# Mixer state updated for two heads at once, a norm moved into the scans, semaphores cleared in the following block

### Which function is being tuned?

```python
# layer 0: x = x + conv_attn_hybrid(group_norm(x))
xm = m(x1) + x1 * s1 + (m(x2) + x2 * s2)      # x2: x1's channels regrouped; m: mamba with 16 states, inner width 256
xm = _ln(xm, gamma, beta)
out = xm @ W_p.T + b_p
# inside m, per token:
h = dA * h + (dt_t * u_t)[..., None] * B_t[:, None, :];  y_t = einsum('bdn,bn->bd', h, C_t)
y = ys + u * D_skip;  return y * silu(z) @ W_out.T
# layer 1 starts with group_norm over 32 groups of the whole image, then a convolution

# layer 3: t = t + mamba3(ln(t)) forwards + mamba3 backwards, 4 heads, head width 64, 64 states, in chunks:
states = einsum('bcln,bclh,bclhp->bchpn', Bc, decay_st, xc)
new = st + carry * dec[:, :, None, None]      # the state handed from chunk to chunk
Y_off = einsum('bcln,bchpn,bclh->bclhp', Cc, prev, exp(Acs))
```

### What was edited?

The clearing of semaphores moves into the SyncE program of the next block. The layer norm, projection and residual of tiles 0 to 6 of layer 0 move into the scan block (`VARIANCE` and `PROJECT` fills, the scaling on GpSimd), with the centring folded into the out-projection's weights; the last tile is finished in a block of its own. The last two products with C and the last gating go to VectorE. In layer 3, B stands between two zero blocks, and one matmul each is made for the even and the odd heads; the state of two heads is updated by one instruction over 128 partitions.

```diff
 class Part:
     def __exit__(self, *exc):
-        if exc[0] is None and self.held:
-            with self.nc.Block() as block:
-                @block.sync
-                def _(sp):
-                    for held in self.held:
-                        sp.sem_clear(held)
+        free_cleared()
+        if self.held:
+            ENDED.append((self.held, self.semaphores))
...
+                clear_ended(sp)          # at the end of the next block's SyncE program
...
 # build_mamba, weights
-                        nc.tensor.transpose(banks[0][:, WOUT_AT + h * CH:WOUT_AT + (h + 1) * CH], wout[:, chunk(h, CH)],
-                                            const.ident[:])
+                        nc.tensor.matmul(banks[0][:, WOUT_AT + h * CH:WOUT_AT + (h + 1) * CH], wout[:, chunk(h, CH)],
+                                         const.center[:], start=True, stop=True)
...
 # build_mamba, TensorE
-                    pe.wait_ge(gated_done, 2 * HALVES * (t + 1))
-                    into_pre(t, "OUT", [(wout_t[:, h, :], gated[v][:, h, :]) for v in range(2) for h in range(HALVES)]
-                             + [(skip_t[:], normed[:, bass.ds(t * TILE + TAPS - 1, TILE)])])
+                    wait_past(pe, pre_drained, FILL[t, "OUT"])
+                    nc.tensor.matmul(pre_ps[:], skip_t[:], normed[...], start=True, stop=False)
+                    for v in range(2):
+                        for h in range(HALVES):
+                            ...   # waits for this half's gating, then matmul(pre_ps, wout_t[:, h, :], gated[v][:, h, :])
+                def variance(t):
+                    pe.wait_ge(squared, t + 1)
+                    into_pre(t, "VARIANCE", [(const.mean[:], square[:])])
+
+                def project(t):
+                    pe.wait_ge(mixed_normed, t + 1)
+                    into_pre(t, "PROJECT", [(const.ident[:], const.x[:, chunk(t)]), (wp_t[:], mixed[:, chunk(t)])])
...
+                nc.tensor.transpose(y_ps[0][:, 0:CH], skip_t[:], const.ident[:]).then_inc(skip_turned, 1)
+                nc.tensor.matmul(y_ps[0][:, CH:CH + 1], const.center[:], out_b[:], start=True, stop=True
+                                 ).then_inc(skip_turned, 1)
                 for n in range(NS):
                     convolve(n, 0)
+                pe.wait_ge(skip_taken, 2)
+                nc.tensor.matmul(y_ps[1][:, 0:CH], turned_skip[:], const.center[:], start=True, stop=True
+                                 ).then_inc(centred, 1)
...
 # build_mamba, ScalarE
                 take(TAKE_AT[0][1], 0)
+                act.wait_ge(centred, 1)
+                nc.scalar.activation(skip_t[:], y_ps[1][:, 0:CH], ACT.Copy).then_inc(centred_taken, 1)
...
+                    nc.scalar.activation(square[:], pre_ps[:], ACT.Square, bias=out_b[:, 0:1]).then_inc(squared, 1)
...
+                    nc.scalar.activation(rstd[:], pre_ps[:], ACT.Ln, bias=const.eps[:, 0:1]).then_inc(pre_drained, 1)
+                    nc.scalar.activation(rstd[:], rstd[:], ACT.Exp, scale=-0.5).then_inc(rstd_done, 1)
...
+                    nc.scalar.activation(const.x[:, chunk(t)], pre_ps[:], ACT.Identity, bias=bp[:, 0:1]
+                                         ).then_inc(pre_drained, 1)
...
 # build_mamba, VectorE, behind the last scan
+                for n in range(NS - SEEN_BY_DVE, NS):          # SEEN_BY_DVE = 2
+                    ...   # seen = state * c_wide
+                for h in range(HALVES):
+                    ...   # gated = y_ps * gate
+                for t in range(NT - 1):
+                    dve.wait_ge(projected_out, t + 1)
+                    norm_groups.take(t)
...
 # build_mamba, GpSimd
+                    if n == NORM_AT and q >= 3 and q % 2:
+                        t = (q - 3) // 2
+                        pool.wait_ge(rstd_done, t + 1)
+                        nc.gpsimd.tensor_tensor(mixed[:, chunk(t)], mixed[:, chunk(t)], rstd[:], ALU.mult
+                                                ).then_inc(mixed_normed, 1)
...
 # layer 1's fill
-            nc.gpsimd.memset(padded[:], 0.0).then_inc(made, 1)
-            nc.gpsimd.memset(strips[:], 0.0).then_inc(made, 1)
+            ...   # only the edges of padded and strips
-            build_layer_norm(nc, const, "ln1", src=mixed, project=project, fill=fill, groups=groups)
+        finish_first_norm(nc, const, mixed, square, rstd, groups, project, fill)   # last tile alone; fill(pool) beside it
...
 # run_ssd, TensorE
-                    wait_past(pe, state_done, HEADS * c)
-                    nc.tensor.matmul(state_ps[:].rearrange("n h p -> n (h p)"),
-                                     b_tok[u % 2][:].rearrange("s d n -> s (d n)"),
-                                     xdd[u % 2][:].rearrange("s h p -> s (h p)"), start=True, stop=True
-                                     ).then_inc(state_new, 1)
+                    wait_past(pe, state_done, HALVES * c)
+                    for odd in range(2):
+                        last = nc.tensor.matmul(state_ps[:, odd::2, :],
+                                                b_tok[u % 2][:, 1 - odd:3 - odd, :].rearrange("s d n -> s (d n)"),
+                                                xdd[u % 2][:, odd::2, :], start=True, stop=True)
+                    last.then_inc(state_new, 1)
...
 # run_ssd, VectorE
-                    nc.vector.tensor_copy(b_tok[u % 2][:], turn_ps[:, 2, 0:NS].unsqueeze(1).to_broadcast([CH, 2, NS])
-                                          ).then_inc(b_tok_done, 1)
+                    nc.vector.tensor_copy(b_tok[u % 2][:, 1, :], turn_ps[:, 2, 0:NS]).then_inc(b_tok_done, 1)
...
-                    for h in range(HEADS):
-                        p, at = h // 2, slice(NS * (h % 2), NS * (h % 2 + 1))
+                    for p in range(HALVES):
-                            nc.vector.scalar_tensor_tensor(out=state[at, p, at], in0=state[at, p, at],
-                                                           scalar=scalar(t, u, DCH)[at, h:h + 1],
-                                                           in1=state_ps[at, h, :], op0=ALU.mult, op1=ALU.add
-                                                           ).then_inc(state_done, 1)
+                            nc.vector.scalar_tensor_tensor(out=state[:, p, :], in0=state[:, p, :],
+                                                           scalar=scalar(t, u, DCH)[:, p:p + 1],
+                                                           in1=state_ps[:, 2 * p:2 * p + 2, :].rearrange("n h p -> n (h p)"),
+                                                           op0=ALU.mult, op1=ALU.add).then_inc(state_done, 1)
```

More of the change, by code:

```diff
@@ L22, with clear_ended, free_cleared @@
 NT = BATCH * TPB
+ENDED, CLEARED = [], []
+def clear_ended(sp):
+    for held, stack in ENDED:
+        for semaphore in held:
+            sp.sem_clear(semaphore)
+        CLEARED.append(stack)
+    ENDED.clear()
+def free_cleared():
+    for stack in CLEARED:
+        stack.close()
+    CLEARED.clear()
 class Part:
     def __init__(self, nc, name):
-        self.nc, self.name, self.stack, self.held = nc, name, ExitStack(), []
+        self.nc, self.name, self.stack, self.semaphores, self.held = nc, name, ExitStack(), ExitStack(), []
     def __enter__(self):
+        free_cleared()
         self.stack.__enter__()
@@ L49, in sem @@
     def sem(self, name):
[L50 removed]
+        held = self.semaphores.enter_context(self.nc.semaphore(f"{self.name}_{name}"))
         self.held.append(held)
@@ L813, in build_mamba @@
                 FILLS.append(((r - 3) // 2, "OUT"))
+            if r >= 4 and r % 2 == 0:
+                FILLS.append(((r - 4) // 2, "VARIANCE"))
+        FILLS += [(0, "PROJECT"), (1, "PROJECT"), (2, "PROJECT"), (NT - 2, "VARIANCE")]
+        FILLS += [(t, "PROJECT") for t in range(3, NT - 1)]
         FILLS.append((NT - 1, "OUT"))
@@ L1042, in step @@
                         finish(q // 2 - 1)
+                    if n == VARIANCE_AT + 1 and q >= 3 and q % 2:
+                        take_variance((q - 3) // 2)
+                    if q == RUNS - 1 and n - 1 in PROJECT_AT:
+                        take_projected(PROJECT_AT.index(n - 1))
                 copy_dtu(0)
@@ L1184, in load_conv, with finish_first_norm, _, layer1 @@
     sp.dma_start(conv.pw_b[:], column(w["b_pw"])).then_inc(conv.loaded, 16)
-def layer1(nc, const, conv, mixed, project):
+def finish_first_norm(nc, const, mixed, square, rstd, groups, project, fill):
+    LAST = chunk(NT - 1)
+    with Part(nc, "ln1") as part:
+        variance = part.ps("variance", [CH, TILE])
+        projected = part.ps("projected", [CH, TILE])
+        var_done, log_done, rstd_done, normed_done, projected_done, added = part.sems(
+            "var_done log_done rstd_done normed_done projected_done added")
+        with nc.Block() as block:
+            @block.sync
+            def _(sp):
+                clear_ended(sp)
+            @block.gpsimd
+            def _(pool):
+                fill(pool)
+            @block.tensor
```

(24 more changed lines are left out.)

123 lines of the change are left out of this document (95 added, 28 removed).

### What does the profiler show before the change?

The page is one execution under the profiler, slowest core; times in us unless marked ns, Lnnn a source line. Parts: engine busy times, 40 slices in busy tenths (PEclk is TensorE's granted clock), DMA queues, the critical chain, the costliest instruction groups (busy, mean ns, idle before and its releaser), DMA issues. The chain is left out here.

```text
span 2172.0 us, 23866 instructions; the slowest of 8 cores (2131.7 to 2172.9 us)
## 1 busy us (share of the span) xinstructions
PE 1866.2 (86%) x6873; PEld 837.8 (39%) x6873; DVE 1636.0 (75%) x2299; ACT 1238.9 (57%) x2365; POOL 1149.0 (53%) x803
## 2 busy tenths in 40 slices
PE   7789898989888987679699999988977788888778
PEld 3233333333333332233244444434544455445334
DVE  4899999999999999557577788876015887888341
ACT  5666666666676766333354455544026788888420
POOL 1799999999999999739200000001102555555310
PEclk9999999999999999999788899998997888899889
DMA  4354444444444444100060000001833233232065
GB/s 100 127 159 169 169 165 159 156 156 156 158 168 165 171 158 156 58 1 0 7 211 1 1 1 1 1 1 59 256 112 93 78 102 103 78 88 88 0 184 147
DMA packets 87824, 225.92 MB, mean 104 GB/s; under 512 B 16678, under 2 KB 43022, under 8 KB 69262
## 3 DMA queue, kind: packets, MB, share of 16 engines
q1 hardware_dynamic: 86170, 224.38, 31.8%
q10 hardware_dynamic: 1524, 0.02, 0.0%
HBM read 222.15 MB, written 2.23 MB: 103 GB/s over the span
## 5 line engine op out<-in xcount | busy, mean ns | idle before, releaser
L1079 DVE TENSOR_TENSOR_SCAN m_state<-m_fade_ps,m_carried,m_driven 128x512 f32<-128x512 f32 x512 | 620.5, 1263 | 21.4 <-ACT m_fade_ps L1008 21.4
L1140 POOL TENSOR_TENSOR m_seen<-m_state,m_c_wide 128x1024 f32<-128x1024 f32 x256 | 599.0, 2362 | 32.6 <-DVE m_state L1079 26.4
L909 PE MATMUL m_y_ps<-m_seen,k_ident 128*128 128x512 f32 x1024 | 494.9, 610 | 44.9 <-POOL m_seen L1140 44.7
L1008 ACT ACTIVATE m_fade_ps<-m_dt,m_decay 128x512 f32<-128x512 f32 x512 | 349.4, 689 | 259.9 <-DVE m_state L1079 259.5
L909 PEld LDWEIGHTS m_y_ps<-m_seen,k_ident 128*128 128x128 f32 x1024 | 186.7, 191 | 328.9 <-issue 207.5
L1517 ACT ACTIVATE at_weight<-at_score_ps,at_below 128x512 f32<-128x512 f32 x256 | 176.0, 688 | 175.4 <-PE at_score_ps L1477 141.2
L1067 DVE TENSOR_TENSOR m_driven<-m_dtu_ps,m_b_wide 128x1024 f32<-128x1024 f32 x192 | 228.9, 1199 | 0.9 <-DVE m_carried L1093 0.9
L223 POOL TENSOR_TENSOR k_x<-k_x,f_raw 128x512 f32<-128x512 f32 x8 | 12.5, 1557 | 386.7 <-DVE f_raw L217 386.7
L1529 DVE TENSOR_TENSOR at_w_low<-at_weight,at_w_high 128x512 f16<-128x512 f32 x256 | 177.3, 693 | 8.8
L1108 POOL TENSOR_TENSOR m_driven<-m_dtu,m_b_wide 128x1024 f32<-128x1024 f32 x64 | 151.0, 2359 | 37.0 <-POOLq L36 37.0
L1527 DVE CAST at_w_high<-at_weight 128x512 f16<-128x512 f32 x256 | 109.2, 427 | 74.1 <-ACT at_weight L1517 57.1
(11 more groups left out here) (458 smaller groups left out, 3247.7 us busy)
## 6 DMA issues: line engine op xcount, KB each, us to landing
m_b_wide<-rows_dram SPq DMA_DIRECT2D x64, 1024.0 KB, 7.3
m_c_wide<-rows_dram SPq DMA_DIRECT2D x64, 1024.0 KB, 6.3
f_ring<-in_L_ffn_weight SPq DMA_DIRECT2D x96, 512.0 KB, 12.1
s_wide<-sf_rows SPq DMA_DIRECT2D x8, 1024.0 KB, 6.4
s_wide<-sb_rows SPq DMA_DIRECT2D x8, 1024.0 KB, 5.8
f_ring<-in_L_ffn_weight SPq DMA_DIRECT2D x32, 256.0 KB, 6.4
s_pairs<-sf_rows SPq DMA_DIRECT2D x16, 256.0 KB, 8.0
s_pairs<-sb_rows SPq DMA_DIRECT2D x16, 256.0 KB, 6.9
```

The lines of the kernel that those rows point to most:

```text
L909: nc.tensor.matmul(y_ps[h][:], const.ident[:], seen[:, n % AHEAD, h, :], start=False, stop=(n == NS - 1)).then_inc(y_done, 1)
L1008: nc.scalar.activation(ring_bank(q, n, h)[:], dt[q % 2][:, h, :], ACT.Exp, scale=decay[:, h, n:n + 1]).then_inc(fade_done, 1)
L1079: nc.vector.tensor_tensor_scan(state[:, n % AHEAD, h, :], ring_bank(q, n, h)[:], driven[:, s % DRIVES, h, :], carried[q % 2][:, h, n:n + 1 ...
L1140: nc.gpsimd.tensor_tensor(seen[:, n % AHEAD, :, :], state[:, n % AHEAD, :, :], c_wide[g % 2][:, s % ROWS, :].unsqueeze(1).to_broadcast([CH ...
```

### How fast was the old version?

| | before |
|---|---|
| time, median of 3 runs | 2153.31 us (2151.05 to 2154.06) |
| profiled execution, its own time | 2174.84 us |
| span of the slowest core in it | 2172.0 us on the page (2172.9 in the trace's views) |
| spans of the 8 cores | 2131.7 to 2172.9 us, granted clock 0.923 to 0.943 |
| PE / DVE / ACT / POOL busy | 1866.2 / 1636.0 / 1238.9 / 1149.0 us |
| scans (L1079) | 512 of 1263 ns, 620.5 us, idle before them 21.4 us |
| product with C (L1140, POOL) | 256 of 2362 ns, 599.0 us |
| first scan starts, last scan ends | 63.4 us, 902.1 us |

### What happened to the run time?

The edit saved 3.8% of the run time.

| | before | after |
|---|---|---|
| time, median | 2152.36 us (2151.05 to 2154.06) | 2070.4 us (2070.3 to 2070.68) |
| span of the slowest core in the profiled execution | 2172.0 us | 2068.9 us |
| granted clock of the cores | 0.923 to 0.943 | 0.939 to 0.957 |
| PE / DVE / ACT / POOL busy | 1866.2 / 1636.0 / 1238.9 / 1149.0 us | 1829.3 / 1581.7 / 1240.6 / 1153.7 us |

The ratio is 0.9619 (95% interval 0.9602 to 0.9636): the kernel is 82 us faster, about twice the 42 us that were forecast, and outside the range.

A forecast was written before the change was run, and what follows sets the result against it. VectorE was taken to set the pace around the scans, with TensorE and ScalarE nearly as busy in the mixer. Terms -24 + 3 + 4 - 3 - 9 - 13 = -42 us, from 2153 to 2111 us; 2092 to 2133 in 8 of 10.

The forecast's parts named there:

- Norm behind the scans: Last scan to layer 1: 24 us less; extra operations inside the scans plus 3; VectorE running dry at their start plus 4.
- the 24 us forecast for the stretch: Last scan to layer 1: of a 47.7 us chain some 24 us stay, two boundaries (about 2.5) included; 24 go.
- the term for the clears: Blocks that only clear semaphores go away at about ten boundaries: minus 3 into the scans, minus 9 elsewhere.
- 3 + 4: Scan block: ScalarE's and GpSimd's extra operations stalling VectorE, plus 3 us; VectorE running dry at the start, plus 4.
- the forecast one: Start of the scans: ScalarE waits for TensorE's centred matrix, next fades come some 5 us later, VectorE runs dry: plus 4.
- Boundaries: About ten boundaries lose their clear-only blocks: minus 3 us at the one into the scans, minus 9 elsewhere.
- Mixer: Bidirectional mixer, layer 3: two updates for four and a shorter copy save VectorE 31 us, of which 13 were counted.
- the discount: Mixer: only 13 of 31 us counted, as TensorE and ScalarE are nearly as busy and VectorE waits 45.6 us before updates.
- What was feared for the mixer: Mixer: the split state matmul costs TensorE 0.3 us per chunk, part of the way to 2160 us.
- The strongest way to slower: GpSimd and ScalarE delay 16 scan runs by 3 us each, split matmul costs 0.3 per chunk: 2160 us; slower 0.02.

### Why the direction was right and the size half of it

**The main cause.** The time falls by 82 us, and the largest single part, 33 us, comes from the mixer, where two state updates of 343 ns take the place of four of 279 ns. With the mixer of before in the new kernel the time was about 2103 us; with the four updates alone put back, and all else of the new mixer kept, it was 2105.3 us, against 2070.4. VectorE's shorter work shows up on TensorE in two places: it waits less, and its matmuls run at a higher clock. Clears in blocks of their own cost 24 to 27 us (2097.5 us by the median, 2094 by the ratio), and the norm outside the scans 15 (2085.6 us). The three add up to 72 to 75 us. The rest of 7 to 10 us is within the intervals of these runs (9 to 14 us each) and isn't attributed.

**Norm behind the scans, forecast -24 + 3 + 4 = -17: close.** The stretch behind the last scan shrank from 50.5 to 25.0 us in the traces, some 20 us of it by the norm (44.7 against 25.0 us with the norm alone put back). The rest, some 5 us, came with the clears: the 24 us forecast for the stretch held two boundaries, and the term for the clears didn't set them apart, so they may stand in the forecast twice. The extra work inside the scans costs 3 to 5.5 us, and most of that is one stall of VectorE at the start of the scans, 4.21 us, where ScalarE waits for the centred weights; 3 + 4 were forecast. The wait is the forecast one, but the kernel before had already lost 2.60 us around there. Net 15 us when undone.

**Boundaries, forecast -3 - 9 = -12: mis-sized, 24 to 27.** The step that failed is the price of a boundary: 3 us were counted for the one into the scans and 1 us for each of some nine others. The idle time of VectorE at the boundary into the scans fell from 3.91 to 0.36 us, as counted. But with the clears put back into blocks of their own there are 13 boundaries at which no engine works, 27.6 us in all (2.1 us each in the mean, 3.8 at two of them), and 3.5 us in all are left with the clears moved. These 24 us are nearly the whole of what the clears cost. How much of a boundary is the meeting of all engines and how much the clears one by one wasn't measured. A second, smaller effect wasn't in the forecast at all. The timeline of the kernel before shows the gap in front of the last expert layer, core 0:

```profile
2099.59 1.07 PE L1883 MATMUL f3x_hidden_ps<-f_ring,f_wide 128*32 128x512 f32 x2 [2.34 <-PEq L36]
```

and its windows show what TensorE does behind it:

```profile
2099.60:2106.00 6.40, 6.40 (x18) 1.65 (x20) 0.00 (x0) 1.43 (x2) 6.40 (x1) 0.54 0.12 12
2106.00:2129.60 23.60, 23.60 (x114) 7.08 (x110) 0.00 (x0) 0.00 (x0) 0.68 (x1) 1.00 1.01 305
```

The kernel after, core 0, waits less and starts at twice the rate:

```profile
2000.05 0.62 PE L2047 MATMUL f3x_hidden_ps<-f_ring,f_wide 128*32 128x512 f32 x2 [0.91 <-PEq L1925]
```

Behind the longer gap the granted clock is 0.54, near the lower of TensorE's two levels, for 6.4 us with 18 matmuls; behind the shorter one it is 1.00 from the start, with 30 matmuls in the same time. The hidden layer's matmuls need 27.1 us instead of 30.0. The fall isn't certain: before, it came on six of the eight cores, and on cores 5 and 6 the clock stayed at 1.00 behind the same 2.34 us; with the clears alone put back it came on four. With the wait of 0.91 us it came on none. The Trainium skill, page "TensorE: Matmul & The Clock Gate", section "Part 1: The HAM clock gate", says that the clock of an idle TensorE is 1.2 GHz; the trace agrees where the clock fell (0.54, against 1.00 behind the shorter wait).

**Mixer, forecast -13 of 31 us of VectorE: mis-sized, 33.** The step that failed is the discount. I argued that TensorE and ScalarE are nearly as busy as VectorE there, that VectorE itself waits 45.6 us before the updates, mostly for TensorE, and that so more than half of the saved time would turn into waiting. In the mean of the eight cores VectorE is busy 49 us less, not 31, and idle 16 us more (60.5 to 76.5 us), so a third turned into waiting and 33 us came off the stretch. What the discount had wrong is TensorE's busy time, which it took for a floor: it fell from 299.2 to 280.4 us, though each chunk has one matmul more, while the mean clock rose from 0.91 to 0.965. TensorE's idle time fell too, from 51.5 to 37.2 us.

- The updates' time was paid nearly in full. With four updates in place of two, VectorE was busy 32.5 us more, the mixer took 30.3 us more and the kernel 32 to 35. With three memsets a chunk that nobody waits for, placed behind the updates, VectorE was busy 14.2 us more, the mixer took 13.1 us more and the kernel 9 to 14. That is about 0.9 us for each us in both runs, so nothing here shows that the place in the chunk matters. Yet not all of VectorE's time has this price: between the whole mixer of before and the new mixer with four updates VectorE is busy 16.8 us less, in the product and the copy, and the mixer is only 5.5 us shorter. Why that part is worth less stays open.
- Most of it shows up in TensorE's matmuls and not in its waits. With the same matmuls, TensorE was busy 280.4 us and idle 37.2 after, 293.3 and 37.4 with the memsets, and 303.6 and 44.3 with the four updates. So 23 of the 30.3 us of the four updates are matmuls that took longer. Over the cores of one kernel the stretch changed by about 2.5 us for each 0.01 of clock, and an estimate from that puts about 14 of the 33 us on the clock. The two estimates, 14 and 23 us, can't be brought together here, since no run moved the clock alone. Which of TensorE's waits lowers the clock isn't shown either. The one ahead of the out-projection doesn't settle it: it is 1.98 us before and 1.47 us after, but also 1.47 with the four updates, and its four matmuls took over 2.9 us in 83 of 128 tiles before, 30 after and 89 with the four updates.
- A product that the diff doesn't touch went from 1118 to 713 ns (12.6 us of VectorE in all). This was my first rival for the main cause and it fell: with four updates the product stayed at 691 ns, and the mixer was as long as before (347.9 against 350.7 us). By that difference it is worth 3 us together with the shorter copy, or 5.5 us against the 353.4 us of the mixer of before in the new kernel.

What was feared for the mixer didn't come: with the split state matmul turned back into one, the time was 2069.7 us, no different.

**Sum, forecast -42, measured -82.** Norm and start came out close to the forecast. The clears were too small by about 12 to 15 us, because the boundaries were more and dearer than counted, and the mixer by 20, because TensorE's busy time, taken as fixed, fell by 19 us.

**The strongest way to slower**, GpSimd and ScalarE delaying every run of scans by 3 us and the split matmul costing 0.3 us per chunk (together up to 2160 us), did not happen: the scans' stretch grew by 2.4 us in all.

### What carries over to other kernels?

Where engines hand work round in a ring, don't price a saving by the engines' busy shares: here VectorE was idle for a quarter of the mixer, and still each us of work added to it cost about 0.9 us in two runs, while other work on it cost less. Don't take the busy time of TensorE for a floor while its mean clock is below 1.00. Look at the granted clock in the few microseconds behind each of its waits; a gap of 2.34 us cost 2.9 us more in the matmuls that followed, on the cores on which the clock fell. Measure the busy time that added work really brings: 28 us of short memsets, added up one by one, made VectorE busy 14 us more. A boundary with a block whose only content is clearing semaphores cost 1.1 to 3.8 us, and with the clears in the next block's SyncE program under 0.6 us.

### What did the runs show of the hardware that was not expected?

- The start order of two engines, by some 30 ns, decided which of two instructions was held up. In one chunk before, GpSimd's 128x256 scaling (621 ns) started 0.03 us ahead of VectorE's 128x512 product with both operands in SBUF, and the product took 1.12 us. After, with the copy of B ahead of it 66 ns shorter (282 to 216 ns), VectorE started 0.03 us ahead: its product took 0.69 us, and GpSimd's scaling 1.12 in that chunk, 851 ns in the mean. Over all cores GpSimd was first in 248 of 256 such chunks before, and VectorE in 240 after. In the eight in which GpSimd was first after, the product took 1128 ns again. The Trainium skill, page "SBUF — State Buffer", section "Who interferes with whom", says that a VectorE instruction with two inputs in SBUF contends with a GpSimd instruction that reads SBUF, and that the order of issue decides which of them is blocked; the trace agrees (1118 and 621 ns before, 713 and 851 ns after).
- The same wait of 2.34 us at a boundary was followed by matmuls at 0.54 for 6.4 us on six cores and at 1.00 on the other two. Inside a tile of the mixer the clock also fell to 0.51, with no wait longer than 1.98 us around it.
- The same program, on cores side by side in one execution, ran its mixer in 335.7 us at a clock of 0.95 and in 356.1 us at 0.87. With a wait of 1.47 us ahead of them, the out-projection's matmuls took 1.96 us in one kernel and 3.47 us on a core of another, so the wait just ahead doesn't settle the clock by itself.
- The product of the states with C, 128x1024, takes about 1.2 us on VectorE and 2.36 us on GpSimd; behind the last scan VectorE is free, and two of them moved there. What that move alone is worth wasn't run.
